# The gated layer of a graph network: one edge loop with accumulating scatters, or two edge loops around a table sorted by source block

## The chip, the cores and the metric

The kernel runs on one core of one Trainium2 chip. Its time is device time in microseconds (us) of one execution of the whole program. Before the change three executions took 8212.45, 8216.67 and 8219.34 us (median 8216.67). The profile is of one more execution.

## The reference, cut to what matters

Four layers of a graph network run over 6250 nodes of width 128 and 106250 edges, which come sorted by destination. The change is in the second layer, here called the gated one. `e` is a 106250 x 128 array with one gate per edge and feature, `a` holds the two ends of each edge:

```
    def _L1_gnn_ref(r, e, a):
        rij = r[a[:, 0]] * e
        rji = r[a[:, 1]] * e
        out = jax.ops.segment_sum(rij, a[:, 1], num_segments=r.shape[0])
        out = out + jax.ops.segment_sum(rji, a[:, 0], num_segments=r.shape[0])
        return out
    ...
    x = _layernorm(x + _L0_gnn_ref(x, edge_index, L0_gnn_W, L0_gnn_b), axis=-1)
    x = _layernorm(x + _L1_gnn_ref(x, edge_attr_128, edge_index_t), axis=-1)
```

So every edge sends the row of its source to its destination and the row of its destination to its source, each multiplied by the edge's own gates. The first direction sums over edges that lie side by side. The second sums by source, which is in random order.

## The kernel before

**Units and visits.** Edges are cut into 208 units of 512, an edge per partition and column k (128 x 4). A unit's destinations lie in one block of 128 consecutive nodes whose first node is the visit's base; there are 208 visits here, in 26 turns of 8 (`TV`), and each of four buffers (`R`, `slot(b)`) is used by every fourth visit. The loops over visits are hardware loops with the first and the last turn unrolled (`turns`, `rolling`). There is no planner: each engine has its own program in order, and semaphores tie them.

**Setup (L237 to L610).** `setup_edges` turns indices into floats, `setup_visits` makes the visit tables, `setup_degrees` counts destinations and, on the sync engine, fills four tables `tab0` to `tab3` in HBM with zeros.

**First layer (L838).** `edges_gcn` does per visit four gathers on POOL (`gather_unit`, L783, one row of `hs` per partition), one-hot matrices of the destinations on DVE (`build_hot`, L813), four f32 matmuls that sum the rows by destination in PSUM (L962), and an addition into `acc` (L826). Besides, PE and ACT compute a small network on edge features (L957, L967, L944, L948): the matmul L967 waits for the activation L944 of the same visit, and the next visit's matmuls stand behind it in PE's queue.

**Gated layer (L1062).** `edges_gated` does both directions in one visit:

- to the destination: four gathers of `x1` (L783, tile `l_xs`), times the gates (L1183), four f32 matmuls with the one-hot (L1225), added into `acc` (L826);
- to the source: the block of 128 destination rows is spread over the edges by bf16 matmuls with a turned one-hot (L655, L1211), times the gates (L1177). Edges with the same source in one column k are summed by four f32 matmuls with a matrix "same source" (L1159, L1220) and copied by ACT (L1199). Four indirect DMAs on POOL (L1125) then add one row per partition to the rows of `tab0` to `tab3` in HBM. DVE finds for each edge whether an earlier partition of its column has the same source (L1162 to L1175), and sends such edges to spare rows.

A scatter waits for the previous scatter to the same table, and POOL's queue takes four gathers and four scatters in turn:

```
                for k in range(K4):
                    eng.wait_ge(tab_added[k], (i * TV + b) * 16)
```

**Node part (L1236).** `nodes_gated` goes over 13 groups of 512 nodes. SP reads the four tables, POOL adds them and `x_row` (L1265 to L1273), PE turns `acc`, and DVE adds and normalizes (L1304, L180 to L194). The layers behind it don't change.

## Time and profile before

| | |
|---|---|
| profiled execution | 8224.09 us |
| its span, first to last instruction | 8222.4 us |
| granted TensorE clock, mean | 0.648 of full speed |
| busy: PE, DVE, ACT, POOL | 57%, 54%, 10%, 62% of the span |
| HBM traffic | 114 GB/s over the span |

The profile's page gives busy shares of each engine over the whole span. They average over stages with different limits, so a change in one stage has to be read from that stage. Stages follow each other with a barrier between, and their borders can be read from the first instruction of each. DMA issues by POOL (gathers and scatters) count as busy POOL time; this is the time in which POOL makes the transfer's descriptors, not the transfer.

### The profile page before, as it was taken

The numbers are of one execution on the slowest core, as the hardware profiler recorded it, in microseconds if no ns is written. First come the engines' busy times: TensorE is split into PE (matmuls) and PEld (weight loads), VectorE is DVE, ScalarE is ACT, GpSimd is POOL, SyncE is SP. The second block draws the span as 40 slices with busy tenths as digits, with TensorE's granted clock in tenths as the row PEclk, the third lists the DMA queues.
The fourth block names the chain that finished last, engine by engine and source line by source line (L and its number), as shares of the span: only waits on it lengthen the run. The fifth ranks groups of instructions, "written<-read, shape, count | busy, mean of one in ns | idle before, by whom it ended". The sixth has DMA issues, their size and how long they took to land. (4 is left out here: it accounts for less than half of the span.)

```text
span 8222.4 us, 114577 instructions
## 1 busy us (share of the span) xinstructions
PE 4708.2 (57%) x25979; PEld 3557.7 (43%) x25979; DVE 4455.2 (54%) x12284; ACT 789.3 (10%) x1853; POOL 5061.7 (62%) x4834
## 2 busy tenths in 40 slices
PE   2588886233333333333324666665499999708966
PEld 1477775133333333333322555552255555406744
DVE  7422223544444444444436777774666666658967
ACT  0111111000000000000001000001111111101112
POOL 0377776577777777777775777770266666404631
PEclk9755555566656666666656888886655555558977
DMA  3122222355555555555544555550588888613420
GB/s 124 38 55 55 55 55 67 96 98 96 98 96 98 98 97 99 96 98 99 96 85 142 149 148 147 148 139 6 159 249 248 248 248 247 193 17 97 124 59 13
DMA packets 1031359, 941.63 MB, mean 115 GB/s; under 512 B 398155, under 2 KB 845331, under 8 KB 1030219
## 3 DMA queue, kind: packets, MB, share of 16 engines
q0 software_dynamic: 266480, 437.26, 23.8%
q1 hardware_dynamic: 654851, 447.95, 20.7%
q10 hardware_dynamic: 109824, 54.54, 2.2%
q14 instruction: 178, 1.46, 0.1%
q8 instruction: 26, 0.43, 0.0%
HBM read 759.44 MB, written 179.79 MB: 114 GB/s over the span
## 5 line engine op out<-in xcount | busy, mean ns | idle before, releaser
L1125 POOL DMA_INDIRECT tab<-l_total,l_to_i x832 | 1326.7, 1595 | 345.2 <-issue 228.5
L1220 PE MATMUL l_pres<-l_xd,l_same 128*128 128x128 f32 x1664 | 402.8, 418 | 1800.7 <-DVE l_xs L1183 1800.7
L813 DVE TENSOR_SCALAR l_hot<-iota,rel 128x128 f32<-128x128 f32 x3328 | 792.3, 311 | 830.3 <-PE l_sums L962 804.4
L1220 PEld LDWEIGHTS l_pres<-l_xd,l_same 128*128 128x128 f32 x1664 | 344.6, 307 | 1843.6 <-DVE l_xs L1183 1843.6
L783 POOL DMA_INDIRECT l_ks<-kvm,l_idx x832 | 787.8, 947 | 440.5 <-issue 328.2
L783 POOL DMA_INDIRECT l_xs<-x,l_idx x832 | 827.5, 995 | 257.0 <-issue 221.3
L783 POOL DMA_INDIRECT l_kvs<-kv,l_idx x832 | 810.5, 974 | 281.8 <-issue 225.2
L783 POOL DMA_INDIRECT l_msg<-hs,l_idx x832 | 787.7, 947 | 270.9 <-issue 197.2
L1904 PE MATMUL l_q<-l_slab,l_pt 128*128 128x256 bf16 x2496 | 682.4, 412 | 0.0
L962 PE MATMUL l_sums<-l_hot,l_msg 128*128 128x128 f32 x1664 | 427.2, 438 | 190.7 <-DMA l_msg<-hs,l_idx 190.7
L1183 DVE TENSOR_TENSOR l_xs<-l_xs,l_ea 128x512 f32<-128x512 f32 x208 | 143.7, 691 | 694.1 <-DMA l_xs<-x,l_idx 694.1
L962 PEld LDWEIGHTS l_sums<-l_hot,l_msg 128*128 128x128 f32 x1664 | 370.5, 328 | 291.5 <-issue 223.6
L1913 PE MATMUL l_kadd<-l_wk,l_te 35*128 35x128 f32 x1664 | 430.9, 438 | 105.6 <-DMA l_tb<-parts 105.6
L1431 PE MATMUL l_both<-l_hot,l_msg 128*128 128x128 f32 x1664 | 288.8, 326 | 335.3 <-DVE l_msg L1374 335.1
L1913 PEld LDWEIGHTS l_kadd<-l_wk,l_te 35*128 35x128 f32 x1664 | 369.8, 324 | 130.4 <-DMA l_tb<-parts 106.2
L1431 PEld LDWEIGHTS l_both<-l_hot,l_msg 128*128 128x128 f32 x1664 | 241.9, 224 | 402.6 <-DVE l_msg L1374 400.3
L967 PEld LDWEIGHTS l_pd<-l_wd,l_hid 128*128 128x128 f32 x1664 | 379.9, 333 | 0.0
L1199 ACT ACTIVATE l_total<-l_pres 128x512 f32<-128x512 f32 x208 | 124.2, 597 | 2631.4 <-PE l_pres L1220 2471.5
L1172 DVE TENSOR_TENSOR l_off<-l_off,src_f 128x4 f32<-128x4 f32 x208 | 34.0, 164 | 631.2 <-DMA tab<-l_total,l_to_i 606.7
L1225 PE MATMUL l_sums<-l_hot,l_xs 128*128 128x128 f32 x1664 | 362.3, 392 | 0.0
L967 PE MATMUL l_pd<-l_wd,l_hid 128*128 128x8 f32 x1664 | 356.6, 344 | 0.0
L1225 PEld LDWEIGHTS l_sums<-l_hot,l_xs 128*128 128x128 f32 x1664 | 348.4, 308 | 0.0
(361 smaller groups left out, 8864.3 us busy)
## 6 DMA issues: line engine op xcount, KB each, us to landing
l_places<-rel_rows SPq DMA_DIRECT2D x624, 128.0 KB, 3.5
l_ea<-in_ea SPq DMA_DIRECT2D x208, 256.0 KB, 2.9
l_src_all<-in_src_row SPq DMA_DIRECT2D x208, 256.0 KB, 3.5
v_rows<-l_ks ACTq DMA_DIRECT2D x208, 256.0 KB, 5.3
l_v<-v_rows SPq DMA_DIRECT2D x208, 256.0 KB
l_slab<-q_parts SPq DMA_DIRECT2D x416, 96.0 KB
l_slab<-x_parts SPq DMA_DIRECT2D x208, 96.0 KB, 3.4
l_slab<-m_parts SPq DMA_DIRECT2D x208, 96.0 KB
```

The lines of the kernel that those rows point to most:

```text
L783: return eng.indirect_dma_start(out=out, out_offset=None, in_=table, in_offset=bass.IndirectOffsetOnAxis(ap=idx, axis=0))
L813: made = eng.tensor_scalar(hot[:, slot(b), k, :], net.iota[:, :], place, None, ALU.is_equal)
L962: mm = eng.matmul(sums[s][:, :], msg[:, s, k, :], hot[:, s, k, :], start=(k == 0), stop=(k == K4 - 1))
L967: mm = eng.matmul(pd[:, k, :], hid[:, k * P:(k + 1) * P], wd2[:, :], start=True, stop=True)
L1125: eng.indirect_dma_start(out=tabs[k], out_offset=bass.IndirectOffsetOnAxis(ap=to_i[:, slot(b), k:k + 1], axis=0), in_=total[:, slot(b), k, ...
L1183: eng.tensor_tensor(xs[:, s], xs[:, s], ea[:, s], ALU.mult).then_inc(gated[s], 1)
L1199: eng.activation(total[:, slot(b)], pres[b % 2][:, :, :], ACT.Copy).then_inc(total_in[slot(b)], 1)
L1220: mm = eng.matmul(pres[b % 2][:, k, :], same[:, s, k, :], xd[:, s, k, :], start=True, stop=True)
L1225: mm = eng.matmul(sums[s][:, :], xs[:, s, k, :], hot[:, s, k, :], start=(k == 0), stop=(k == K4 - 1))
L1431: mm = eng.matmul(sums[a], msg[:, a, k, :], hot[:, a, k, :], start=(k == 0), stop=(k == K4 - 1))
L1904: eng.matmul(q[b % 2][:, k, :], pt[:, s, k * P:(k + 1) * P], slab[:, s, c, :], start=(c == 0), stop=False, skip_group_check=True)
L1913: mm = eng.matmul(kadd[s][:, k, :], te[:, s, k * P:(k + 1) * P], wk[:, :], start=True, stop=True)
```

## The change

It takes `edges_gated`, its four tables and their zeroing away, and does the source direction by a table `sorted_rows` in HBM, with a row per edge, ordered by the source's block of 128 nodes (49 blocks, each block's rows padded to whole units of 512). A row has 132 floats: 128 of data, then the source's place within its block.

- `setup_edges` splits the source index into block and place in block (two integer operations and two casts, in place of one cast; one memset more).
- `setup_order`, new: for each of the 49 blocks one DVE comparison over all edges (128 x 832), whose accumulator output is the number of edges per partition; two matmuls make prefix sums over partitions and totals; then tables `place0`, `sorted_unit`, `sorted_base` and `block_end`.
- `edges_gcn` gets a second task on DVE: twice per turn `rank` compares, scans and merges 128 x 832 elements, which gives each edge its place in the table. Before its loop ACT writes zeros over 50 units of the table, 264 KB each.
- `edges_gated_out`, new: per visit the spreading matmuls, the product with the gates, and four indirect DMAs on POOL that write rows of 528 bytes to the table, with no addition. Edges outside the visit's window go to spare rows.
- `edges_gated_in`, new: per visit the gather direction as before, the gates read a second time; besides ten units of the sorted table per turn of eight visits: read by a plain DMA, one-hot matrices of the place in block (`spread`), four f32 matmuls, an addition into `acc` (`add_back`). Visits 3 and 7 of a turn take two units, the others one (`sorted_turn`).
- `nodes_gated` reads no table and has no POOL work.

Cut to its core:

```diff
+SR = SW // 2
+NB = (N + P) // P
+SU = NU + NB + 1
+ST = 512
+ROW = D + 4
+BC = 2 * VMAX // TV
 
...
+        units, ends, one_less = (n.sb(x, [P, BC]) for x in ("units", "ends", "one_less"))
...
+                for c in range(NB):
+                    steps.done(eng.tensor_scalar(same[:, :], net.src_block[:, :], float(c), 0.0, ALU.is_equal, ALU.add, accum_out=counts[:, c:c + 1]))
+                    steps.settle()
+                assert steps.n == 1 + NB
+                eng.wait_ge(spread, 1)
...
+                steps.done(eng.tensor_tensor_scan(ends[:, :], units[:, :], units[:, :], 0.0, ALU.add, ALU.max))
...
+                steps.done(eng.scalar_tensor_tensor(out=net.place0[:, :], in0=units[:, :], scalar=float(UNIT), in1=before[:, :],
+                                                    op0=ALU.mult, op1=ALU.add))
...
+                eng.tensor_copy(net.sorted_unit[:, :], tabs[:, 0, :])
+                eng.tensor_copy(net.sorted_base[:, :], tabs[:, 1, :])
...
+def edges_gated_out(net, x1_parts):
...
+                for i in turns(eng, turn_count(net, eng)):
+                    for b in range(TV):
+                        s = slot(b)
+                        eng.wait_ge(to_in[s], nth(i, b) + 1)
+                        eng.wait_ge(gated[s], nth(i, b) * 2 + 2)
+                        mark(eng, marks)
+                        for k in range(K4):
+                            eng.indirect_dma_start(out=net.sorted_rows, out_offset=bass.IndirectOffsetOnAxis(ap=to_i[:, s, k:k + 1], axis=0),
+                                                   in_=rows[:, s, k, :], in_offset=None).then_inc(put[s], 16)
...
+                    for b in range(TV):
+                        s = slot(b)
...
+                        eng.wait_ge(put[s], nth(i, b) * 64)
+                        eng.wait_ge(to_in[before], done_before)
+                        eng.wait_ge(dve, done)
+                        mark(eng, marks)
+                        eng.scalar_tensor_tensor(out=inside[:, :], in0=rel, scalar=float(1 - P), in1=rel, op0=ALU.add, op1=ALU.mult).then_inc(dve, 1)
+                        eng.tensor_copy(rows[:, s, :, D:D + 1], net.src_low[:, u4].unsqueeze(2)).then_inc(gated[s], 1)
+                        eng.wait_ge(dve, done + 1)
+                        mark(eng, marks)
+                        eng.scalar_tensor_tensor(out=inside[:, :], in0=inside[:, :], scalar=0.0, in1=net.place[:, u4],
+                                                 op0=ALU.is_le, op1=ALU.mult).then_inc(dve, 1)
+                        for visit in later(i, b, 3, final):
+                            build_turned(net, eng, *visit, places, places_in, pt, pt_in, q_in)
+                        eng.wait_ge(dve, done + 2)
+                        mark(eng, marks)
+                        eng.tensor_tensor(to_i[:, s, :], inside[:, :], net.dump[:, :], ALU.add).then_inc(to_in[s], 1)
+                        eng.wait_ge(q_in[s], nth(i, b) + 1)
+                        eng.wait_ge(ea_in[s], nth(i, b) * 16 + 16)
+                        eng.tensor_tensor(rows[:, s, :, 0:D], q[s][:, :, :], ea[:, s], ALU.mult).then_inc(gated[s], 1)
...
+def edges_gated_in(net, x1, acc):
...
+                        for j in sorted_turn(b):
+                            t = sorted_slot(j)
+                            eng.wait_ge(backed[t], sorted_nth(i, j))
+                            mark(eng, marks)
+                            eng.dma_start(back[:, t], net.sorted_rows[bass.ds(sorted_units[j] * UNIT, UNIT), :].rearrange(
+                                "(p k) d -> p k d", k=K4)).then_inc(back_in[t], 16)
...
+                def add_back(i, j, base):
+                    t = sorted_slot(j)
+                    eng.wait_ge(backed[t], sorted_nth(i, j) + 1)
+                    at = acc[:, bass.ds(base, P)]
+                    eng.tensor_tensor(at, at, backs[t][:, :], ALU.add).then_inc(backs_free[t], 1)
+                    eng.wait_ge(backs_free[t], sorted_nth(i, j) + 1)
...
+                def spread(i, j):
+                    t = sorted_slot(j)
+                    eng.wait_ge(back_in[t], sorted_nth(i, j) * 16 + 16)
+                    eng.wait_ge(backed[t], sorted_nth(i, j))
+                    mark(eng, marks)
+                    for k in range(K4):
+                        made = eng.tensor_scalar(low[:, t, k, :], net.iota[:, :], back[:, t, k, D:D + 1], None, ALU.is_equal)
+                    made.then_inc(low_in[t], 1)
...
+                for i, final in rolling(eng, last_turn(net, eng)):
+                    bases = look_up_bases(net, eng, i)
+                    sorted_bases = look_up_sorted(net, eng, net.sorted_base, i, NP - P)
+                    for b in range(TV):
+                        s = slot(b)
+                        for visit in later(i, b, 2, final):
+                            build(*visit)
+                        eng.wait_ge(ea_in[s], nth(i, b) * 16 + 16)
+                        eng.wait_ge(got[s], nth(i, b) * 64 + 64)
+                        mark(eng, marks)
+                        eng.tensor_tensor(xs[:, s], xs[:, s], ea[:, s], ALU.mult).then_inc(gated[s], 1)
+                        for j in sorted_turn(b):
+                            if j:
+                                add_back(i, j - 1, sorted_bases[j - 1])
+                            spread(i, j)
+                        if b:
+                            add(i, b - 1, bases[b - 1])
+                    add_back(i, SW - 1, sorted_bases[SW - 1])
+                    add(i, TV - 1, bases[TV - 1])
...
+                for i in turns(eng, turn_count(net, eng)):
+                    for b in range(TV):
+                        s = slot(b)
+                        for j in sorted_turn(b):
+                            t = sorted_slot(j)
+                            eng.wait_ge(low_in[t], sorted_nth(i, j) + 1)
+                            eng.wait_ge(backs_free[t], sorted_nth(i, j))
+                            for k in range(K4):
+                                mm = eng.matmul(backs[t][:, :], back[:, t, k, 0:D], low[:, t, k, :], start=(k == 0), stop=(k == K4 - 1))
+                            mm.then_inc(backed[t], 1)
+                        two_before, done = past(i, b, 2)
+                        eng.wait_ge(hot_in[s], nth(i, b) + 1)
+                        eng.wait_ge(sums_free[two_before], done)
+                        eng.wait_ge(gated[s], nth(i, b) + 1)
+                        for k in range(K4):
+                            mm = eng.matmul(sums[b % 2][:, :], xs[:, s, k, :], hot[:, s, k, :], start=(k == 0), stop=(k == K4 - 1))
+                        mm.then_inc(summed[s], 1)
...
+                def rank(i, half):
+                    steps = Steps(eng, order, i * 2 + half, 3)
+                    c = bass.ds(i * 2 + half, 1)
+                    steps.settle()
+                    mark(eng, net.marks)
+                    steps.done(eng.tensor_scalar(mine[:, :], net.src_block[:, :], net.blocks[:, c], None, ALU.is_equal))
+                    steps.settle()
+                    mark(eng, net.marks)
+                    steps.done(eng.tensor_tensor_scan(ranks[:, :], mine[:, :], mine[:, :], net.place0[:, c], ALU.add, ALU.max))
+                    steps.settle()
+                    mark(eng, net.marks)
+                    steps.done(eng.copy_predicated(net.place[:, :], mine[:, :], ranks[:, :]))
+                    steps.end()
...
                     for b in range(TV):
+                        if b in (1, 5):
+                            rank(i, b // 4)
...
+                n_turns = turn_count(net, eng)
+                eng.wait_ge(order, n_turns * 6)
+                mark(eng, net.marks)
+                eng.tensor_tensor(net.place[:, :].rearrange("p (u k) -> p u k", k=K4), net.place[:, :].rearrange("p (u k) -> p u k", k=K4),
+                                  bc(net.past_dump[:, :].unsqueeze(1), [P, NU, K4]), ALU.subtract)
...
+                regs = visit_registers(net, eng)[0][0:TV]
+                blanks = net.sorted_rows[(SU - 1) * UNIT:SU * UNIT, :].rearrange("(p k) d -> p k d", k=K4)
+                eng.dma_start(blanks, blank[:, :, :]).then_inc(blanked, 16)
+                for c in range(0, NB, TV):
+                    eng.load(regs, net.block_end[0:1, c:c + TV])
+                    for r in regs[0:min(TV, NB - c)]:
+                        unit = eng.snap(r, min_val=0, max_val=SU - 1)
+                        eng.dma_start(net.sorted_rows[bass.ds(unit * UNIT, UNIT), :].rearrange("(p k) d -> p k d", k=K4),
+                                      blank[:, :, :]).then_inc(blanked, 16)
...
```

## Rows read from the trace of the kernel before

**Rows 1.** Windows by stage: busy us (x instructions) per engine, granted clock, DMA share, GB/s.
```profile
333.87:1396.41 1062.54, 851.76 (x3536) 745.85 (x3536) 223.73 (x1036) 165.15 (x416) 787.69 (x832) 0.50 0.24 57
...
1530.95:4296.87 2765.92, 926.42 (x5824) 873.74 (x5824) 1166.42 (x3120) 124.19 (x208) 2154.22 (x1664) 0.62 0.51 97
4296.87:4390.61 93.74, 14.24 (x52) 9.44 (x52) 64.80 (x195) 10.64 (x26) 65.26 (x52) 0.50 0.49 146
```

**Rows 2.** Costliest groups: busy us, mean ns of one | idle before, releasers.
```profile
L1125 POOL DMA_INDIRECT tab<-l_total,l_to_i x832 | 1326.7, 1595 | 345.2 <-issue 228.5 <-ACT l_total L1199 99.6 <-DMA tab<-l_total,l_to_i 17.1
L783 POOL DMA_INDIRECT l_xs<-x,l_idx x832 | 827.5, 995 | 257.0 <-issue 221.3 <-DMA tab<-l_total,l_to_i 24.4 <-DVE l_to_i L1175 7.6
...
L783 POOL DMA_INDIRECT l_msg<-hs,l_idx x832 | 787.7, 947 | 270.9 <-issue 197.2 <-PE l_sums L962 56.1 <-DMA l_idx<-in_src_tiles 17.6
```

**Rows 3.** Waits of the gated loop: total us, times, longest.
```profile
POOL tab L1125 <- ACT l_total L1199: 99.6, 26, 13.2
...
DVE l_same L1159 <- issue: 172.0, 25, 7.4
```

**Rows 4.** Timeline, end of the gated loop: start, us, instruction [idle before].
```profile
4282.77 1.55 POOL L1125 DMA_INDIRECT tab<-l_total,l_to_i  x1 [0.30 <-issue]
4284.63 1.57 POOL L1125 DMA_INDIRECT tab<-l_total,l_to_i  x1 [0.30 <-issue]
```

**Rows 5.** Timeline, one visit of the first layer's loop.
```profile
599.14 0.94 POOL L783 DMA_INDIRECT l_msg<-hs,l_idx  x1 [0.30 <-issue]
...
600.27 0.88 DVE L813 TENSOR_SCALAR l_hot<-iota,rel 128x128 f32<-128x128 f32 x4 [4.04 <-PE l_sums L962]
...
601.06 0.28 DVE L826 TENSOR_TENSOR a_acc<-a_acc,l_sums 128x128 f32 x1
...
603.09 2.08 PE L962 MATMUL l_sums<-l_hot,l_msg 128*128 128x128 f32 x8 [0.94 <-DMA l_msg<-hs,l_idx]
...
604.96 1.72 PE L967 MATMUL l_pd<-l_wd,l_hid 128*128 128x8 f32 x8
```

**Rows 6.** Timeline, a visit of the gated loop.
```profile
2621.65 1.16 PE L1220 MATMUL l_pres<-l_xd,l_same 128*128 128x128 f32 x8 [0.99 <-DVE l_xs L1183]
```

**Rows 7.** Timeline of DVE in a later loop: the first operation of a turn.
```profile
6020.35 0.16 DVE L1846 SCALAR_TENSOR_TENSOR l_within<-rel 128x4 f32 x1 [1.57 <-issue]
```

**Rows 8.** Timeline of setup on DVE: long operations and a scan.
```profile
47.70 0.57 DVE L469 TENSOR_TENSOR_SCAN s_rows<-s_rows 1x208 f32<-1x208 f32 x1
...
52.56 0.80 DVE L482 TENSOR_REDUCE s_unit<-s_ge 128x3 f32<-128x624 f32 x1
...
75.03 3.14 DVE L574 TENSOR_SCALAR s_hi_i<-s_dst_i 128x832 int32<-128x832 int32 x1 [4.12 <-DMA s_dst_i<-in_dst_tiles]
78.09 0.57 DVE L575 TENSOR_SCALAR s_lo_i<-s_dst_i 128x832 int32<-128x832 int32 x1
78.70 0.59 DVE L577 CAST s_hi<-s_hi_i 128x832 f32<-128x832 int32 x1
```

**Rows 9.** The longest scan, from the groups.
```profile
L2048 DVE TENSOR_TENSOR_SCAN sm_run<-sm_pen,sm_lt 128x6656 f32<-128x6656 f32 x1 | 14.0, 14026 | 0.0
```

**Rows 10.** Windows while the zeros for the tables are written.
```profile
85.00:115.00 30.00, 12.06 (x136) 7.37 (x136) 30.00 (x68) 0.00 (x0) 0.00 (x0) 1.00 1.03 428
```

**Rows 11.** DMAs that ACT issues in a later stage: ns min/median/max, first and last start.
```profile
L1887 ACTq DMA_DIRECT2D v_rows<-l_ks x208: 548/570/725, 5929.7 to 7143.3; - x104
```

**Rows 12.** Timeline, start of the first layer's loop.
```profile
336.44 1.00 POOL L783 DMA_INDIRECT l_msg<-hs,l_idx  x1 [17.62 <-DMA l_idx<-in_src_tiles]
...
341.23 0.60 ACT L944 ACTIVATE l_hid<-l_ph 128x512 f32<-128x512 f32 x1 [27.42 <-PE l_ph L957]
```

**Rows 13.** Timeline of the node part: first group, last group.
```profile
4311.33 2.54 DVE L194 TENSOR_SCALAR x_row<-n_y,n_moments,n_std 128x128 f32<-128x128 f32 x4
...
4384.58 0.69 DVE L1304 TENSOR_TENSOR n_y<-n_turned,n_z 128x512 f32<-128x512 f32 x1 [0.75 <-DVE x_row L194]
...
4387.61 1.12 DVE L194 TENSOR_SCALAR x_row<-n_y,n_moments,n_std 128x128 f32<-128x128 f32 x4
```

More of the change, by code:

```diff
@@ L20 @@
 NP = NT * P
-TR = NP + P
 R = 4
@@ L259, in setup @@
     net.ends = net.table("ends", (2, NU))
+    net.src_block = order.sb("src_block", [P, NU * K4])
+    net.src_low = order.sb("src_low", [P, NU * K4])
+    net.place = order.sb("place", [P, NU * K4])
+    net.place0 = order.sb("place0", [P, BC])
+    net.blocks = order.sb("blocks", [P, BC])
+    net.sorted_unit = order.sb("sorted_unit", [1, ST], I32)
+    net.sorted_base = order.sb("sorted_base", [1, ST], I32)
+    net.block_end = order.sb("block_end", [1, BC], I32)
+    net.dump, net.past_dump = order.sb("dump", [P, K4]), order.sb("past_dump", [P, K4])
     setup_edges(net)
     setup_visits(net)
-    setup_degrees(net, x_row, tabs)
+    setup_order(net)
+    setup_degrees(net, x_row)
 def rows_of(table, lo, n=GC):
@@ L344, in _ @@
                 eng.memset(net.ident[:, :], 0.0).then_inc(pool_built, 1)
-                eng.memset(net.lower[:, :], 1.0).then_inc(pool_built, 1)
+                eng.memset(net.upper[:, :], 1.0).then_inc(pool_built, 1)
                 eng.memset(net.expand[:, :], 1.0).then_inc(pool_built, 1)
@@ L375, in _ @@
                 steps = Steps(eng, dve)
-                steps.done(eng.tensor_copy(net.src_f[:, :], src_i[:, :]))
+                steps.done(eng.tensor_scalar(src_hi[:, :], src_i[:, :], 7, None, ALU.logical_shift_right))
+                steps.done(eng.tensor_scalar(src_lo[:, :], src_i[:, :], P - 1, None, ALU.bitwise_and))
+                steps.done(eng.memset(net.place[:, :], 0.0))
+                steps.settle()
+                steps.done(eng.tensor_copy(net.src_block[:, :], src_hi[:, :]))
+                steps.done(eng.tensor_copy(net.src_low[:, :], src_lo[:, :]))
                 steps.done(eng.tensor_copy(net.type_f[:, :], type_i[:, :]))
@@ L537, in setup_degrees @@
+def setup_degrees(net, x_row):
     nc, dram = net.nc, net.dram
@@ new lines, in sorted_slot, with sorted_nth, sorted_past, sorted_registers @@
+def sorted_slot(j):
+    return j % SR
+def sorted_nth(i, j):
+    return i * (SW // SR) + j // SR
+def sorted_past(i, j, k):
+    return sorted_slot((j - k) % SR), none_below(i * (SW // SR) + (j - k) // SR + 1)
+def sorted_registers(net, eng):
+    if (eng.engine, "sorted") not in net.registers:
+        net.registers[eng.engine, "sorted"] = [eng.alloc_register(f"sorted{k}") for k in range(SW)]
+    return net.registers[eng.engine, "sorted"]
+def look_up_sorted(net, eng, table, i, most):
+    regs = sorted_registers(net, eng)
+    eng.load(regs, table[0:1, bass.ds(i * SW, SW)])
+    return [eng.snap(r, min_val=0, max_val=most) for r in regs]
@@ L2403, in _, with layers_before_attention @@
                         turn(*group)
+def layers_before_attention(net, x_row, hs, x1, x1_parts, dec_rows):
+    layer = net.scope("a_")
+    with layer:
+        acc, hs_row = layer.sb("acc", [P, NP]), layer.sb("hs_row", [P, NT, D])
+        clear(net, "c0_", [acc])
+        project(net, "p0_", ["L0_gnn_W"], hs, x_row, scale=net.dinv, keep=hs_row)
+        edges_gcn(net, hs, acc, dec_rows)
+        nodes_gcn(net, acc, hs_row, x_row, x1, x1_parts)
+    layer = net.scope("b_")
+    with layer:
+        acc = layer.sb("acc", [P, NP])
+        clear(net, "c1_", [acc])
+        edges_gated_out(net, x1_parts)
+        edges_gated_in(net, x1, acc)
+        nodes_gated(net, acc, x_row)
 def graph_network(nc, dram, out):
@@ L2410, in graph_network @@
         x_row = net.sb("x_row", [P, NT, D])
-        tabs = [net.table(f"tab{k}", (TR, D)) for k in range(K4)]
-        setup(net, x_row, tabs)
         hs, x1 = net.table("hs", (NP, D)), net.table("x1", (NP, D))
```

446 lines of the change are left out of this document (214 added, 232 removed).

## The prediction

> **What bounds the kernel now.** I read the windows by stage first, since the busy shares of the whole span say nothing of one stage. The gated loop takes 2765.9 us of 8222 [rows 1]: 208 visits at 13.3 us. POOL is busy 2154 of them, no other engine more than 1166. The costliest groups say with what: 832 scatter-adds at 1595 ns and 832 gathers at 995 ns, and before each some 0.3 us in which POOL waits for nothing that shows, the cost of an issue [rows 2]. A visit's eight are 4 x (1.60 + 0.30) + 4 x (1.00 + 0.30) = 12.8 us, so POOL's queue is the bound and the other 0.5 us are waits: for ACT's copy 99.6 us in 26 times, mostly at turn borders [rows 3]. The first layer has the same gathers and nothing else on POOL, and runs at 1062.5 / 208 = 5.1 us a visit, POOL's pace again (4 x 1.25) [rows 1, 2]. Every visit of the change must be read against these 5.0 us. PE stands there at a granted clock of 0.50, its lower level (1.2 of 2.4 GHz), although it is busy 852 of 1062 us, and at 0.62 in the gated loop [rows 1].
>
> **The writing loop (`edges_gated_out`).** It issues four scatters a visit without addition. The trace has no such scatter. From below it is bounded by the gather, 0.94 us + 0.30 [rows 5]; from above by the scatter-add, 1.55 + 0.30 where nothing disturbs it [rows 4]. I take the gather's 1.25: one list of indices and one row in and out, whereas the add also has to read its target. Four are 5.0 us, 208 visits 1040 us (bounds 1040 and 1540). DVE has per visit a product of 0.69, the turned one-hot 0.35 and six small operations, about 2.5 us; PE twelve bf16 matmuls, under 1.5; both work in four buffers ahead of POOL, so they are hidden, and would cost 1.5 us a visit only if they became serial with POOL. POOL's first scatter waited 13.2 us for the pipe to fill [rows 3], and 10.7 us lie between the last one's end and the next stage [rows 1, 4]: 1040 + 13 + 11 = 1064 us.
>
> **The summing loop (`edges_gated_in`).** POOL: four gathers, 5.0 to 5.2 us a visit (944 ns with little DVE work beside it, 995 with much [rows 2]), 40 to 41.6 us a turn. PE: 8 + 10 groups of four f32 matmuls. Such a group is 2.08 us alone and 1.87 when the next follows (603.09 to 604.96) [rows 5], 1.16 at the high clock [rows 6]. I take the low one, because the first layer, with PE as full of f32 work, never left it. 18 x 1.87 = 33.7 us a turn. On top of this PE idles where DVE can't be ahead. In visits 3 and 7 the second unit's one-hot stands behind `add_back`, which waits for PE: 0.25 + 0.28 + about 0.2 for DVE's wait on itself + 0.88 = 1.6 us, twice. At a turn's end all is drained: last addition 0.7, two register tables, the gates' product and two one-hots 2.3. One such table is 1.57 us in a later loop [rows 7], two are 6.9 us in the gated loop (172.0 / 25), where waits for loads may hide in it [rows 3]; I take 2.7. Together 33.7 + 3.2 + 5.7 = 42.6, say 43 us a turn: just over POOL's 41.6. 26 turns are 1118 us. Start 4 and end 21 us (last landing, product, two groups, 10.7 for the border): 1143 us. Bounds: 26 x 40 + 25 = 1065 (high clock, POOL at 1.25), and 26 x (43 + 4.2) + 25 = 1252 (6.9 us of tables). DVE itself is busy about 3.3 us a visit and hidden. SP issues 3.25 DMAs a visit, 2 us, hidden.
>
> So 2766 us become 1064 + 1143 = 2207: -559 us.
>
> **The order.** Counting: 49 comparisons over 832 elements, one after the other, nothing beside them. A comparison without accumulator over as many elements takes 0.57 us, one cast 0.59, 0.62 from start to start; a reduction or a two-tensor operation over 624 takes 0.80 [rows 8]. 832 at the slower rate are 1.02 us, 1.16 with the wait and the reading of the accumulator. Bounds 0.62 and 1.35; I take 1.16, 57 us, since an accumulator is a reduction. Some 15 small steps, two products, eight transposes, two copies of 512 and the barrier: 11 us. Sum 68 us, on the path (range 41 to 78).
> For this price the Trainium skill (SBUF — State Buffer, Who interferes with whom) speaks against the change: `tensor_scalar` can enter a two-port mode, but "not the form that also writes out its accumulator". The rows agree only in so far as the reduction runs at the slow rate; by the rule the fast price of 0.62 is out, and by the fast price the sum would be 27 us less.
>
> `setup_edges` grows by about 2.6 us (four operations of 0.6 and a memset); `setup_degrees` loses the table zeroing, whose POOL memset stretched a DVE operation to 3.14 us where its twin took 0.57 [rows 8]. Net 0. The zeroing's DMAs lay beside DVE's loop.
>
> `rank` in the first layer: 0.6 for the comparison; a scan costs 0.57 us for 208 and 14.03 for 6656 elements [rows 8, 9], so 1.9 for 832; `copy_predicated` isn't in the trace, 0.59 to 1.9, I take 1.0. With waits 4.0 us in two of eight visits, on a DVE that works 1.2 of 5.0 us and sits idle 4.0 before each one-hot [rows 5], with two visits of lead. Hidden; without the cover 52 x 4.0 = 208 us. It can still hold POOL up, as gathers beside one-hots take 1.00 instead of 0.94. I take 0.1 us for each rank, 5 us (0 to 31).
> The Trainium skill (SBUF — State Buffer, A bandwidth-pool intuition that's wrong) says that a DVE operation in a two-port mode locks POOL out of writing descriptors until it ends. Of `rank` that hits the comparison alone: 52 x 0.57 = 30 us at worst, 25 above my term.
>
> Blank units: 50 DMAs of 264 KB, 13.5 MB. Zeros were written at 428 GB/s [rows 10], so 32 us of DMA; on ACT's queue a DMA takes 0.57 us to issue [rows 11] and about 0.25 more for its register, 40 us in all. ACT's first activation, 4.8 us after the first gather before [rows 12], waits for that, PE's L967 for ACT, the sums of visit 1 for PE, and POOL for these after five visits, 25 us. 40 + 5 - 25 = 20 us of POOL's time are lost and not regained (bounds 0 and 45).
>
> **Node part.** It takes 93.7 us for 13 groups, 7.2 each [rows 1]. POOL's additions stretch DVE's L194 to 2.54 us, where it takes 1.12 once POOL is done, and the last group then needs 3.0 + 1.1 + 0.75 = 4.9 us [rows 13]. 13 x 4.7 + 3 = 64: -30 us (-15 to -40).
>
> **Sum.** -559 + 68 + 5 + 20 - 30 = -496. The profiled execution's own 8224.1 us become 7728; it lies 7.4 us above the median, so the forecast is 7720 us. It spans 7600 (accumulator at 0.62, loop 2 at 1065, blanks 0) to 7880 (tables 6.9, blanks, POOL's lockout).
>
> **Rivals.**
> A, order or writing half hidden: a plain scatter half way to the add (1.40 instead of 1.25, +125 us), or DVE late by `rank` (+208). 7845 to 7930, taken as 7900. For it: neither scatter nor `copy_predicated` is in the trace. Against: the idle 4.0 us.
> B, the descriptors of a scatter are what costs, not the addition: 1.86 each. +2.45 x 208 = +510, 8230 us, no change. For it: all plain indirect DMAs in the trace read. Against: nothing in the rows ties the 0.6 us to the direction.
> C, slower: in the summing loop DVE and PE take turns instead of overlapping, since each `spread` stands behind an `add_back` that waits for PE, and `add` waits for the sums. Then a visit is DVE's 3.3 + PE's 3.8 + 0.3 = 7.4 us, a turn 8 x 7.4 + 2 x 3.7 + 2.7 = 69.3: +26 x 26.3 = +684, 8404 us. It decides from 43 + 496 / 26 = 62 us a turn. Against: `spread` of the next visit comes before the `add` that waits for this one.
> D, the change doesn't do what it says: the border of the two loops or the 528-byte rows make DMAs the bound. DMA engines are 0.51 busy at 97 GB/s in the loop before [rows 1]; per visit there would be some 0.6 and 0.85 MB in 5 us, 170 GB/s at most; 7900 with it.
>
> **Numbers.** Forecast 0.68, A and D 0.15, B 0.10, C 0.07. What can be told from no change is about 0.2%, 16 us. Faster: 0.68 + 0.15 + 0.03 of B (scatter a little under the add) = 0.86; same: 0.04 of B; slower: 0.03 of B + 0.07 = 0.10. The range is 7600 to 8050: nearly all of the forecast, and A and D.
>
> **What would show it.** POOL's group of plain scatters at 0.94 to 1.0 us and the writing loop at 5.0 us a visit (B: 1.55 and 7.4). The summing loop's turn at 43 us with the clock near 0.5 (C: over 62). The 49 comparisons at 1.0 us or more. The first layer's loop 15 to 50 us longer, its POOL idle at its start only. The prediction is wrong if plain scatters take over 1.5 us or a turn of the summing loop over 55.

## The result, and the profile after

The changed kernel takes 7808.3 us (median of 4, 7806.9 to 7811.3) where the kernel before took 8214.6 (8212.4 to 8219.3) in the same job: a ratio of 0.9505 (95%: 0.9489 to 0.9522), 406 us less. The forecast was 7720, 496 us less by its sum; the sign was right and the measured time lies inside the range of 7600 to 8050, 88 us above the forecast. The spans of the profiled executions, 8222.4 and 7807.8, differ by 414.6 us, and the stages below add up to that.

The windows of the changed kernel, in the columns of [rows 1]: the counting of the blocks, the first layer's loop, the writing loop, the summing loop, the gated node part.

```profile
75.47:136.97 61.50, 3.04 (x12) 1.78 (x12) 55.00 (x116) 0.00 (x0) 0.13 (x1) 1.00 0.00 0
397.38:1538.67 1141.29, 851.80 (x3536) 745.94 (x3536) 411.01 (x1193) 165.15 (x416) 845.59 (x832) 0.50 0.25 65
1673.97:2758.63 1084.66, 303.68 (x2496) 249.04 (x2496) 320.55 (x1251) 0.00 (x0) 806.86 (x832) 0.50 0.53 146
2758.63:3918.75 1160.12, 639.53 (x3744) 582.60 (x3744) 652.86 (x2546) 0.00 (x1) 808.85 (x832) 0.76 0.53 155
3918.75:3981.24 62.49, 14.24 (x52) 9.44 (x52) 44.25 (x195) 10.63 (x26) 0.00 (x1) 0.50 0.00 0
```

| stage | before, us | after, us | difference | forecast |
|---|---|---|---|---|
| setup of edges and degrees | 268.0 | 269.1 | +1.1 | 0 |
| counting, tables of the order | - | 61.5 | +61.5 | +68 |
| first layer's loop | 1062.5 | 1141.3 | +78.8 | +25 |
| gated loop; writing + summing | 2765.9 | 1084.7 + 1160.1 | -521.1 | -559 |
| gated node part | 93.7 | 62.5 | -31.3 | -30 |
| all else | 4032.2 | 4028.7 | -3.5 | 0 |

The costliest groups answer to [rows 2]: lines of POOL's gathers and scatters.

```profile
L1126 POOL DMA_INDIRECT l_msg<-hs,l_idx x832 | 845.6, 1016 | 291.9 <-issue 215.2 <-PE l_sums L1340 59.4 <-DMA l_idx<-in_src_tiles 17.4
L1126 POOL DMA_INDIRECT l_xs<-x,l_idx x832 | 808.9, 972 | 348.7 <-issue 223.8 <-PE l_sums L1004 108.8 <-DMA l_idx<-in_src_tiles 16.1
L801 POOL DMA_INDIRECT sorted_rows<-l_rows,l_to_i x832 | 806.9, 970 | 267.0 <-issue 223.1 <-DVE l_rows L838 25.0 <-DVE l_to_i L835 18.9
```

A plain scatter takes 970 ns, where one that adds took 1595. The first layer's gathers, whose loop the change touches only by DVE's and ACT's side work, went from 947 to 1016 ns, 57.9 us over 832 of them: with the 21 us of the blank units this makes the loop 54 us longer than forecast, the largest part of the miss. The two new loops are 38 us above their forecast, and the other stages together 10 us below.

How the first layer's gathers came to be longer is read in a visit with a rank in it (timeline: start, us, instruction, idle before it).

```profile
802.08 0.64 DVE L1274 TENSOR_SCALAR l_mine<-o_src_block,o_blocks 128x832 int32<-128x832 f32 x1
...
802.38 1.17 POOL L1126 DMA_INDIRECT l_msg<-hs,l_idx  x1 [0.30 <-issue]
...
802.94 1.95 DVE L1277 TENSOR_TENSOR_SCAN l_ranks<-l_mine,o_place 128x832 f32<-128x832 int32 x1 [0.22 <-DVE l_mine L1274]
...
803.85 1.81 POOL L1126 DMA_INDIRECT l_msg<-hs,l_idx  x1 [0.31 <-issue]
...
805.04 1.09 DVE L1280 COPY_PREDICATED o_place<-l_mine,l_ranks 128x832 f32<-128x832 int32 x1
...
805.96 0.96 POOL L1126 DMA_INDIRECT l_msg<-hs,l_idx  x1 [0.30 <-PE l_sums L1340]
```

The gather that starts under the comparison takes 1.17 us, the one that starts under the scan 1.81: it ends 0.77 us after the scan (804.89). All 52 gathers that start under a scan end 0.76 or 0.77 us after it, and 50 of the 51 that start under a comparison 0.82 to 0.84 us after that. With no DVE operation beside them they take 0.95. DVE itself is in time, as forecast: POOL waits for PE longer than 0.3 us only once, 21.6 us for the blank units. POOL pays all the same, 0.87 us a scan and 0.10 us a comparison on average, and 52 of each are 50 us. The other 8 of the 58 us are 10 ns on each gather, those with nothing beside them too (0.954 us, 0.944 before); they stay when the ranks are moved out of the loop, and their cause is not known.

The gather that starts under the masked copy (805.96) takes 0.96 us, but the copy then has only 0.17 us left. This is so for all 52, since the copy starts 0.15 us after the scan, and POOL comes back 1.07 us after it. So these rows do not say whether a masked copy holds a gather.

### The profile page after: what moved, and what is told of

Its sections match the earlier page's. It is cut to its first block and busy times, and to the rows that moved or that the text cites. A ratio compares the mean times of both kernels' runs of the same rounds, so it can differ in the third digit from the quotient of the medians.

```text
span 7807.8 us, 117490 instructions
## 1 busy us (share of the span) xinstructions
PE 4721.5 (60%) x26407; PEld 3515.9 (45%) x26407; DVE 4481.7 (57%) x13238; ACT 665.0 (9%) x1645; POOL 4507.1 (58%) x4785
## 5 line engine op out<-in xcount | busy, mean ns | idle before, releaser
L1156 DVE TENSOR_SCALAR l_hot<-iota,rel 128x128 f32<-128x128 f32 x3328 | 773.2, 300 | 875.8 <-PE l_sums L1340 675.4
L1126 POOL DMA_INDIRECT l_msg<-hs,l_idx x832 | 845.6, 1016 | 291.9 <-issue 215.2
L1126 POOL DMA_INDIRECT l_xs<-x,l_idx x832 | 808.9, 972 | 348.7 <-issue 223.8
L801 POOL DMA_INDIRECT sorted_rows<-l_rows,l_to_i x832 | 806.9, 970 | 267.0 <-issue 223.1
L851 PE MATMUL l_q<-l_slab,l_pt 128*128 128x128 bf16 x2496 | 303.7, 311 | 771.4 <-DVE l_pt L747 765.0
L997 PE MATMUL l_backs<-l_low,l_back 128*128 128x128 f32 x2080 | 400.8, 352 | 561.1 <-DVE l_low L962 558.8
L851 PEld LDWEIGHTS l_q<-l_slab,l_pt 128*128 128x128 bf16 x2496 | 249.0, 144 | 826.2 <-DVE l_pt L747 537.0
L997 PEld LDWEIGHTS l_backs<-l_low,l_back 128*128 128x128 f32 x2080 | 340.8, 249 | 618.0 <-DVE l_low L962 615.9
L825 DVE SCALAR_TENSOR_TENSOR l_inside<-rel 128x4 f32 (+1 forms) x208 | 33.8, 163 | 687.7 <-DMA sorted_rows<-l_rows,l_to_i 686.2
L2082 PEld LDWEIGHTS l_q<-l_slab,l_pt 128*128 128x128 bf16 x2496 | 233.4, 123 | 171.5 <-issue 46.6
L2028 DVE TENSOR_TENSOR l_ks<-l_ks,l_q 128x512 f32<-128x512 f32 x208 | 142.9, 687 | 270.3 <-PE l_q L2083 270.2
```

What stands on the lines that cost most here:

```text
L801: eng.indirect_dma_start(out=net.sorted_rows, out_offset=bass.IndirectOffsetOnAxis(ap=to_i[:, s, k:k + 1], axis=0), in_=rows[:, s, k, :], ...
L825: eng.scalar_tensor_tensor(out=inside[:, :], in0=rel, scalar=float(1 - P), in1=rel, op0=ALU.add, op1=ALU.mult).then_inc(dve, 1)
L851: mm = eng.matmul(q[s][:, k, :], pt[:, s, k * P:(k + 1) * P], slab[:, s, c, :], start=(c == 0), stop=(c == 2))
L997: mm = eng.matmul(backs[t][:, :], back[:, t, k, 0:D], low[:, t, k, :], start=(k == 0), stop=(k == K4 - 1))
L1126: return eng.indirect_dma_start(out=out, out_offset=None, in_=table, in_offset=bass.IndirectOffsetOnAxis(ap=idx, axis=0))
L1156: made = eng.tensor_scalar(hot[:, slot(b), k, :], net.iota[:, :], place, None, ALU.is_equal)
```

## Experiments

Twelve kernels, each the changed one with one edit unless said otherwise, ran in three jobs whose kernel before had medians of 8227.2, 8221.5 and 8223.8 us. So totals are compared by the ratio to the kernel before of the same job. The unchanged stages move too: over the kernels whose summing loop was not touched it took 1129 to 1146 us from first to last gather (1140.5 in the changed kernel), and what follows the gated node part 3820 to 3844. An effect of less than 20 us is therefore read from its own stage. The first layer's loop is steadier: 1119.2 us from first to last gather in the changed kernel, and 1118.8 to 1120.1 in the five others that leave it alone.

**The ranks out of the loop.**

```diff
+                for i in turns(eng, turn_count(net, eng)):
+                    for half in range(2):
+                        rank(i, half)
                 for b in range(2):
                     build(0, b)
...
-                        if b in (1, 5):
-                            rank(i, b // 4)
```

> All 52 ranks are computed before the first visit of the first layer's loop, none beside its gathers. Theory (the ranks hold POOL up): the gathers' 58 us above their time before (845.6 against 787.7) go, their mean returns to 945 to 955 ns; the ranks stand alone and cost 52 x 3.9 = 203 us, of which up to 20 lie beside POOL's first four visits: the kernel takes 125 to 145 us longer than the changed one, 7933 to 7953. Rival (the gathers are longer for another reason, the blank units' writes or the position of the tables): the mean stays at 1016 ns and the kernel takes 185 to 205 us longer.

7943.4 us, ratio 0.9661 (0.9645 to 0.9677), against 0.9505: 128 us more. The gathers' group:

```profile
L1126 POOL DMA_INDIRECT l_msg<-hs,l_idx x832 | 804.6, 967 | 467.9 <-PE l_sums L1341 242.0 <-issue 208.8 <-DMA l_idx<-in_src_tiles 17.2
```

41 of the 58 us are gone. Of the 17 left, 9 are in the first 16 gathers, which now lie beside the ranks and take up to 2.51 us each; the other 8 are the 10 ns on every gather. So the ranks account for 50 of the 58 us. The mean of 967 ns is above the expected 945 to 955 for both reasons, and the time is as expected. The edit prices the cover too: hidden, the ranks cost about 50 us, in the open 128 more.

**The scan twice.** It tests whether the scan holds POOL.

```diff
...
                     steps.done(eng.tensor_tensor_scan(ranks[:, :], mine[:, :], mine[:, :], net.place0[:, c], ALU.add, ALU.max))
+                    steps.settle()
+                    mark(eng, net.marks)
+                    steps.done(eng.tensor_tensor_scan(ranks[:, :], mine[:, :], mine[:, :], net.place0[:, c], ALU.add, ALU.max))
```

> Each rank's scan is issued twice. Theory (a gather that starts under a scan is held until the scan ends, then needs about 0.77 us more): a second 1.95 us of scan holds one more gather, +0.85 to 1.3 us a rank, +44 to +68 us. Rival 1 (DVE has idle time, so its work is hidden): within 5 us. Rival 2 (a rank of 6.1 us no longer fits into the 4.1 us of idle time and the lead is used up): +1.9 x 52 = +99 us, with POOL waiting for PE.

Ratio 0.9550 (0.9534 to 0.9566), +37 us, at the lower edge of what was expected; the loop from first to last gather 1162.3 us against 1119.2, +43. The timeline of one rank:

```profile
817.48 1.95 DVE L1277 TENSOR_TENSOR_SCAN l_ranks<-l_mine,o_place 128x832 f32<-128x832 int32 x1 [0.22 <-DVE l_mine L1274]
...
818.40 1.80 POOL L1126 DMA_INDIRECT l_msg<-hs,l_idx  x1 [0.30 <-issue]
...
819.58 1.95 DVE L1280 TENSOR_TENSOR_SCAN l_ranks<-l_mine,o_place 128x832 f32<-128x832 int32 x1
...
820.50 1.79 POOL L1126 DMA_INDIRECT l_msg<-hs,l_idx  x1 [0.30 <-issue]
```

Each scan lengthens one gather by 0.85 us, and the one behind it is issued later by as much, so it falls under the next scan. 52 x 0.85 = 44 us. The copy is issued once more behind all this, and one of the 52 gathers under it starts earlier than the others, with 0.54 us of the copy left:

```profile
1546.16 1.08 DVE L1283 COPY_PREDICATED o_place<-l_mine,l_ranks 128x832 f32<-128x832 int32 x1 [0.53 <-DVE l_ranks L1280]
1546.69 1.34 POOL L1126 DMA_INDIRECT l_msg<-hs,l_idx  x1 [0.30 <-issue]
```

It takes 1.34 us and ends 0.8 us after the copy.

**The masked copy three times**, in the same way.

> Each rank's copy under a mask (1.09 us) is issued three times. Theory (it holds POOL's gathers up as a scan does): two to three gathers a rank are 0.3 to 0.9 us longer, +40 to +100 us in the first layer's loop. Rival (only the scan and the plain comparison do): no gather longer than before, the loop within 5 us of 1119 from first to last gather, unless DVE's 6.3 us a rank come late.

It ran once (7839.1 us), so only its trace counts. The gathers that start under a masked copy take 0.96 us:

```profile
810.15 0.96 POOL L1126 DMA_INDIRECT l_msg<-hs,l_idx  x1 [0.30 <-issue]
...
810.46 2.32 DVE L1284 COPY_PREDICATED o_place<-l_mine,l_ranks 128x832 f32<-128x832 int32 x2
...
811.41 0.96 POOL L1126 DMA_INDIRECT l_msg<-hs,l_idx  x1 [0.30 <-issue]
```

The loop takes 1122.6 us against 1119.2: +3, where +40 to +100 was expected. But this doesn't show that the copy leaves the gathers alone. A gather and its issue take 1.26 us, a copy and DVE's wait behind it 1.24, so each of the 105 gathers that start under a copy does so 0.10 to 0.17 us before the copy's end, and a hold until that end could not be seen. Six gathers of other runs start earlier under a copy, one with the scan twice (above) and five where the scan is in four pieces. One of the five:

```profile
453.65 1.08 DVE L1287 COPY_PREDICATED o_place<-l_mine,l_ranks 128x832 f32<-128x832 int32 x1
453.78 1.75 POOL L1126 DMA_INDIRECT l_msg<-hs,l_idx  x1 [0.30 <-issue]
```

All five take 1.75 or 1.76 us and end 0.80 us after the copy. So the masked copy holds a gather as the scan does, and costs next to nothing here because of where it falls. That DVE's being busy is not the cause by itself is shown in the writing loop of the changed kernel: 96 scatters start under the product of the gates with rows in PSUM (L838), and take their 0.97 us, and in the kernel before 49 gathers start under a product of the same kind (L1177) and take 0.94.

**The scan in four pieces**, each started from the last column of the one before.

```diff
+                    Q = NU * K4 // 4
+                    for part in range(4):
+                        cut = slice(part * Q, (part + 1) * Q)
+                        first = net.place0[:, c] if part == 0 else ranks[:, part * Q - 1:part * Q]
...
+                        steps.done(eng.tensor_tensor_scan(ranks[:, cut], mine[:, cut], mine[:, cut], first, ALU.add, ALU.max))
```

> Each rank's scan is done in four pieces of 208, chained through the last column. Theory (hold until the end of the one operation under way): a gather waits for at most 0.6 us instead of up to 1.95, the longest gathers fall from 1.80 to under 1.5 us, and 20 to 35 us of the 58 come back: 7773 to 7788. Rival (what counts is how long DVE works in all): the gathers stay as long or grow with DVE's 0.5 us more, 7808 to 7835.

Ratio 0.9487 (0.9471 to 0.9503), which does not tell it from the changed kernel. In its stage, 1112.8 us against 1119.2: -6, where -20 to -35 was expected. Its timeline tells why.

```profile
800.15 2.25 DVE L1284 TENSOR_TENSOR_SCAN l_ranks<-l_mine,l_ranks 128x208 f32<-128x208 int32 x3
800.26 1.30 POOL L1126 DMA_INDIRECT l_msg<-hs,l_idx  x1 [0.30 <-issue]
...
801.86 1.29 POOL L1126 DMA_INDIRECT l_msg<-hs,l_idx  x1 [0.30 <-issue]
```

The hold does end with the piece: a gather under a scan takes 1.30 us here and not 1.8, 0.35 more than alone. But two are hit instead of one. The gather that starts under the second piece is let go at that piece's end, and the next one starts 1.6 us after it, in the middle of the fourth: 2 x 0.35 = 0.70 instead of 0.85. My expectation counted one gather. Four of the 52 copies hold a gather for 0.8 us besides.

**The blank units early**: SP writes them beside the degree loop, not ACT at the start of the first layer's loop. SP's lines, which are the same, are left out here.

```diff
...
             def _(eng):
-                regs = visit_registers(net, eng)[0][0:TV]
-                blanks = net.sorted_rows[(SU - 1) * UNIT:SU * UNIT, :].rearrange("(p k) d -> p k d", k=K4)
-                eng.dma_start(blanks, blank[:, :, :]).then_inc(blanked, 16)
...
                 for i in turns(eng, turn_count(net, eng)):
                     units = look_up_units(net, eng, i)
```

> The 50 blank units are written by SP beside DVE's degree loop instead of by ACT at the start of the first layer's loop. Theory: POOL's one wait of 21.6 us at the loop's start goes, the 13.5 MB lie beside 190 us of DVE work: -21 us, 7787. Rival (the start waits for its first loads and the pipe anyway): under 8 us come back.

Ratio 0.9460 (0.9444 to 0.9476), -37 us. Its loop takes 1096.8 us against 1119.2: -22.4, as expected, and the degree stage is 193.4 against 193.6. The other 15 are 11 in the summing loop and 3 behind the node part, which the edit doesn't touch: no gain of it.

**Comparison and sum apart.**

```diff
-                    steps.done(eng.tensor_scalar(same[:, :], net.src_block[:, :], float(c), 0.0, ALU.is_equal, ALU.add, accum_out=counts[:, c:c + 1]))
+                    steps.done(eng.tensor_scalar(same[:, :], net.src_block[:, :], float(c), None, ALU.is_equal))
+                    steps.settle()
+                    steps.done(eng.tensor_reduce(counts[:, c:c + 1], same[:, :], AX, ALU.add))
```

> Each of the 49 counts is a plain comparison and then a sum over its 832 results, instead of one comparison with an accumulator (1.02 + 0.08 us, 1.06 from start to start). Theory: a plain comparison of 832 is 0.57 to 0.65 us, a sum at 624 elements in 0.80 makes 1.0 for 832, with the waits 1.75 a block: +0.65 x 49 = +32 us. Rival (the plain form is no faster than the accumulating one here): 2.1 a block, +51 us.

Ratio 0.9536 (0.9520 to 0.9552); the counting stage 91.7 us instead of 61.3, +30.4.

```profile
L589 DVE TENSOR_REDUCE s_counts<-s_same 128x1 f32<-128x832 f32 x49 | 50.0, 1021 | 1.7
L587 DVE TENSOR_SCALAR s_same<-o_src_block 128x832 f32<-128x832 f32 x49 | 29.1, 594 | 1.7
```

**Counting in bf16**: block numbers and results in bf16, one cast more.

> The block numbers and the thrown-away results of the 49 comparisons are bf16, the counts stay f32; one cast more. Theory (the accumulating form runs at one rate whatever its type): 1.02 us each, no change but the cast's 0.6 us. Rival (half the bytes, a faster rate): 0.57 each or less, -22 us or more.

Ratio 0.9510 (0.9494 to 0.9526), the stage 61.3 us, unchanged.

```profile
L588 DVE TENSOR_SCALAR_CACHE_REDUCE s_same<-s_block_b 128x832 bf16<-128x832 bf16 x49 | 50.0, 1020 | 1.7
```

The accumulating comparison has the reduction's rate, 1.02 us, with either type; a plain one takes 0.59. What the change's form saves is the plain comparison, not the sum.

**Scatters that add.** The whole table has to be zero before, so SP writes zeros to all of it beside the degree loop, in place of ACT's blank units.

```diff
-                                                   in_=rows[:, s, k, :], in_offset=None).then_inc(put[s], 16)
+                                                   in_=rows[:, s, k, :], in_offset=None, compute_op=ALU.add).then_inc(put[s], 16)
```

> The 832 scatters of the writing loop add to their rows instead of replacing them; the whole table is zeroed beside the degree loop, by SP, in place of the 50 blank units written by ACT. Theory (the addition, not the direction, is what made the old scatters 1.6 us): a scatter goes from 0.97 to 1.55 to 1.60 us, the loop from 1085 to 1085 + 832 x 0.6 = 1585 us; with the 21 us of the blank units back the kernel takes 7808 + 500 - 21 = 8287, if the 70 MB of zeros fit beside the 190 us of the degree loop (428 GB/s need 164). Rival (the old scatters were long because gathers and DVE work of the old loop lay beside them): 1.0 to 1.2 us, at most +190 us.

8288.1 us, ratio 1.0081 (1.0065 to 1.0098): no faster than the kernel before, and 67 us above it.

```profile
L808 POOL DMA_INDIRECT sorted_rows<-l_rows,l_to_i x832 | 1293.7, 1555 | 267.7 <-issue 233.9 <-DVE l_rows L845 22.0 <-DVE l_to_i L842 11.9
```

1555 ns, beside little work of DVE and no gathers. So the addition costs 0.585 us of POOL's time, 487 us over 832, and that is more than the whole gain of 406: had the new loop still added, nothing would have been won. The zeros took 18 us of the degree stage (211.6 against 193.6).

**The summing loop without its sorted units.** It leaves out their loads, one-hots, products and additions, and so half of the sums.

> The summing loop leaves out the sorted units altogether (no loads of them, no one-hots, products or additions), so half of the sums are missing. It shows what POOL's 32 gathers a turn need by themselves. Theory (POOL's pace plus one stall a turn, which the sorted units make): the turn goes from 43.9 to 40.2 to 41 us, the loop from 1160 to about 1065: -80 to -100 us. Rival (the border of the turn, its two register tables, is what costs): a turn of 42 to 43, -25 to -50 us.

Ratio 0.9374 (0.9359 to 0.9390); from first to last gather 1051.3 us against 1140.5, -89 as expected, a turn of 40.4 against 43.9. POOL's 32 gathers at 0.96 + 0.30 are 40.3 of it. PE's granted clock is 0.50 in this loop, its lower level, and POOL doesn't wait for it. The sorted units cost 3.4 us a turn.

Where they cost it is read at a border of two turns of the changed kernel, DVE and POOL:

```profile
3250.60 1.00 DVE L962 TENSOR_SCALAR l_low<-iota,l_back 128x128 f32<-128x128 f32 x4 [0.30 <-DVE b_acc L944]
3253.87 0.29 DVE L944 TENSOR_TENSOR b_acc<-b_acc,l_backs 128x128 f32 x1 [2.27 <-PE l_backs L997]
3254.45 0.96 DVE L962 TENSOR_SCALAR l_low<-iota,l_back 128x128 f32<-128x128 f32 x4 [0.29 <-DVE b_acc L944]
...
3259.39 0.29 DVE L952 TENSOR_TENSOR b_acc<-b_acc,l_sums 128x128 f32 x1 [1.42 <-PE l_sums L1004]
3264.09 0.92 DVE L1156 TENSOR_SCALAR l_hot<-iota,rel 128x128 f32<-128x128 f32 x4 [4.41 <-issue]
```

```profile
3265.60 1.01 POOL L1126 DMA_INDIRECT l_xs<-x,l_idx  x1 [0.30 <-issue]
3271.06 0.99 POOL L1126 DMA_INDIRECT l_xs<-x,l_idx  x1 [4.44 <-PE l_sums L1004]
```

The second one-hot of visit 7 stands behind an addition that waits 2.27 us for PE; then come the two register tables, 4.41 us; and POOL, whose four buffers are all in use, stands 4.44. At all 25 borders POOL stands at this place, the first gather of visit 4, for 1.2 to 4.7 us. The tables' idle time goes 4.4, 3.2, 4.4, 3.2 from turn to turn, 3.8 us on average.

The clock takes part. Windows around this border (the last numbers are granted clock, DMA share and GB/s):

```profile
3236.00:3246.00 10.00, 5.82 (x47) 5.25 (x46) 8.26 (x33) 0.00 (x0) 7.56 (x9) 1.00 0.47 142
3251.00:3256.00 5.00, 2.60 (x10) 2.31 (x11) 2.04 (x9) 0.00 (x0) 3.78 (x5) 0.50 0.32 94
3256.00:3261.00 5.00, 3.25 (x16) 2.95 (x14) 0.58 (x2) 0.00 (x0) 3.78 (x5) 0.50 0.25 59
3261.00:3266.00 5.00, 0.00 (x0) 0.00 (x0) 1.91 (x8) 0.00 (x0) 3.78 (x5) 0.50 0.62 207
```

It falls from 1.00 to 0.50 while PE stands idle for 3.93 us, before its first product of visit 7, and the products that DVE then waits for take 2.07 us, where they take 1.16 in the middle of the turn. In each of the 26 turns it stands at 0.50, read 4 us before the turn's last addition.

**One register table instead of two**, of 18 columns.

```diff
-                    bases = look_up_bases(net, eng, i)
-                    sorted_bases = look_up_sorted(net, eng, net.sorted_base, i, NP - P)
+                    regs = visit_registers(net, eng)[1] + sorted_registers(net, eng)
+                    eng.load(regs, net.both_base[0:1, bass.ds(i, 1), :].rearrange("p t w -> p (t w)"))
```

> DVE reads the 8 bases of the visits and the 10 of the sorted units by one load of 18 registers a turn instead of two, from a table that setup joins (two more copies, 1.4 us). DVE is idle 4.4 us at each border of the summing loop and POOL 4.4 us behind it. Theory (a load has a fixed price of about 1.6 us, much of it independent of the number of registers): 1.5 to 2 us less at each border, on POOL's path, the summing loop 1129 to 1141 becomes 1090 to 1100, -40 to -50 us. Rival (the price goes by registers): no change.

Ratio 0.9499 (0.9485 to 0.9514), no difference, and the loop takes 1145.8 us against 1140.5, within what it moves by itself. My theory fell. DVE after the load of 18, then after the load of 8 in the kernel without the sorted units:

```profile
3264.71 0.89 DVE L1161 TENSOR_SCALAR l_hot<-iota,rel 128x128 f32<-128x128 f32 x4 [5.39 <-issue]
```

```profile
3253.30 0.87 DVE L1138 TENSOR_SCALAR l_hot<-iota,rel 128x128 f32<-128x128 f32 x4 [1.73 <-issue]
```

These are single borders. The load of 18 takes 5.4 and 2.9 us in alternate turns, 4.2 on average; the two loads of 8 and 10 take 4.4 and 3.2, 3.8 on average; the load of 8 takes 1.73 in nearly all. So 8 registers cost 0.22 us each, 18 in two loads 0.21 and in one 0.23: the price goes by registers, and joining the loads saves nothing.

**One-hots ahead of the additions.**

```diff
                         for j in sorted_turn(b):
+                            spread(i, j)
+                        for j in sorted_turn(b):
                             if j:
                                 add_back(i, j - 1, sorted_bases[j - 1])
-                            spread(i, j)
```

> In each visit of the summing loop DVE builds the one-hots of its one or two sorted units before it adds the sums of the unit before, not between. Theory (in visits 3 and 7 PE waits 1.7 us for the second one-hot, which stands behind an addition that waits for PE): the last visit of a turn ends about 2.4 us earlier, all of it comes off POOL's stall at the border, -50 to -62 us. Rival (POOL's four buffers hide what DVE and PE do inside a turn, only the two register tables count): under 10 us.

Ratio 0.9416 (0.9402 to 0.9431), -73 us; the loop 1076.6 us against 1140.5, -64, a little more than expected.

```profile
L1127 POOL DMA_INDIRECT l_xs<-x,l_idx x832 | 822.6, 989 | 270.7 <-issue 238.2 <-PE l_sums L1005 16.6 <-DMA l_idx<-in_src_tiles 15.8
```

POOL's idle time fell from 348.7 to 270.7, though the tables' 4.4 and 3.2 us stand where they stood: two lines in another order hide them. A part may be the clock's: read at the same place, it stands at 1.00 in 7 of the 26 turns here and in none of the changed kernel; no run separates the two.

The gathers take 989 ns instead of 972. Here too they are held by DVE, now by the gates' product (L977), which takes both operands from SBUF. In the changed kernel:

```profile
2919.95 0.68 DVE L977 TENSOR_TENSOR l_xs<-l_xs,l_ea 128x512 f32<-128x512 f32 x1
2920.20 1.25 POOL L1126 DMA_INDIRECT l_xs<-x,l_idx  x1 [0.31 <-issue]
```

49 gathers start under this product in the changed kernel and cost 14 us more than alone; with the stall gone it is 97, and 26 us.

**The four together.**

> Blank units beside the degree loop, scans in four pieces, one register table, one-hots before additions. The first: -22 us, as measured. The second: -6 us, as measured. The last two together can't bring the summing loop below what it took without its sorted units (1051 us from first to last gather against 1129 to 1141): -75 to -85 us. Theory: -105 to -113 us against the changed kernel in the same terms, 7695 to 7705 where it has 7808, a ratio to the kernel before of 0.937. Rival (the two gains at the border overlap or another wait follows): -60 us, 7750.

7721.6 us (7714.0 to 7725.7), ratio 0.9391 (0.9378 to 0.9404): the fastest that computes the whole result, 94 us under the changed kernel by the ratios, where 105 to 113 were expected. The first layer's loop gave 29 us (1089.9), the summing loop 53 (1087.4) and not the 75 to 85 expected: it is 11 us slower than with the new order alone. The joined table is the likely cause. POOL's stalls are back in nine turns, of 0.6 to 2.5 us, and all of them are turns that start with the load's longer idle time, 5.1 to 5.4 us. The version without the joined table was not run.

## Why the prediction was right, and where it was short

**What bounds it.** Right: both new loops run at POOL's pace. **The plain scatter** was taken at the gather's 0.95 us and is 0.970; at 832 of them that is 17 of the 21 us by which the writing loop is longer than forecast (1084.7 against 1064). Rival B (descriptors cost, not the addition) is refuted by the scatters that add: same loop, same rows, 1.555 us. Rival A's half-way price of 1.40 us a scatter with its issue is refuted by the 0.97 + 0.32 measured, and its late DVE by POOL's waits for PE. Rival D (DMAs as the bound) didn't come: the engines are 0.53 busy in both loops, and POOL doesn't wait for a landing after the start.

**The summing loop** came to 1160 us (forecast 1143), a turn of 43.9 (43), but not in the way I worked it out. I had PE at the lower clock with 33.7 us a turn as its pace. The granted clock was 0.76 on average, most groups of four took 1.06 to 1.16 us, and PE was busy 24.6 us a turn. POOL's 40.4 sets the pace, and the border adds 3.4, where the drained pipe of the last visit and the tables (3.8 us on average; I had taken 2.7) outlast POOL's four buffers. My two errors had opposite signs, so it is luck that the turn came out near 43. Rival C (DVE and PE take turns) is what happens in visit 7 of each turn, and only there does it reach POOL; with the one-hots first, it doesn't.

**The counting** was right in kind: 1.02 + 0.08 us, 1.06 from start to start, where I took 1.16. That the accumulating form can't take the fast rate is what the Trainium skill (SBUF — State Buffer, Who interferes with whom) says; the runs agree, 1.02 us against 0.59 plain.

**The blank units**: +20 forecast, -22 when they were taken away. **The node part**: -30 forecast, -31.3 measured.

**The step that failed** is `rank`: "I take 0.1 us for each rank, 5 us (0 to 31)". It measured 50 us, 45 for the scans and 5 for the comparisons, above its upper bound. I had asked whether DVE is late, and it isn't. I had also asked what a DVE operation does to POOL's gathers, and let only the comparison do it. The scan, three times as long as the comparison, holds a gather until it ends; so does the masked copy, but in this loop every gather beneath it starts when the copy is all but over. The Trainium skill's rule that a DVE operation in a two-port mode can lock POOL out of writing descriptors until it ends (SBUF — State Buffer, A bandwidth-pool intuition that's wrong) fits what was seen, a gather that ends 0.76 us after the scan's end every time; I had applied it to the comparison alone. In the traces the scan, the masked copy and the gates' product, which all take two operands from SBUF, hold gathers; the product whose one input lies in PSUM doesn't. Whether a shared port is the mechanism no run here shows; that the hold ends with each single scan, the pieces show.

## What to carry to other kernels

Work put on an idle engine is hidden only if it also leaves alone the queue that sets the pace: look for instructions of that queue that are longer than their median, not only for waits. Before an experiment clears an operation, look at when the others start beneath it: repeated copies fell into step with the gathers, and hid what they do. A scatter without addition cost what a gather cost, so turning "add to the row" into "write to a place of its own and sum later" paid 0.585 us a scatter, against the price of the order and of the second loop. Where buffers are few, look at the border of the turn, and put what needs nobody (one-hots) ahead of what waits (additions).

## What the runs showed that I had not expected

A scan on DVE holds a gather on POOL until the scan ends (1.80 instead of 0.95 us). A masked copy does the same (1.75 us), and so does a product of two operands in SBUF (up to 1.49 us), while under a product with one input in PSUM a scatter keeps its 0.97 us. Cut in four, the scan holds two gathers for 0.35 us each. Register loads go by the number of registers: 1.73 us for 8, and 4.2 on average for 18. And in the summing loop PE's granted clock was 0.76 on average, 1.00 within a turn and 0.50 at its border, while in the first layer's loop, where PE is busy for more of the time (75% against 55%), it stayed at 0.50.
